# The split of the row maxima on GpSimd, constant rows of minus one, and another order of the attention

**Profile.** How to read it: one execution, slowest core, us unless ns; L and a number is a source line. 1 busy time by engine, 2 the same in 40 slices (tenths; PEclk the granted TensorE clock), 3 DMA queues, 4 the chain that set the end, 5 groups by cost and what they waited for, 6 DMA issues and landing times.

```text
span 96.7 us, 1682 instructions; the slowest of 8 cores (94.5 to 96.7 us)
## 1 busy us (share of the span) xinstructions
PE 84.5 (87%) x507; PEld 40.7 (42%) x507; DVE 71.3 (74%) x279; ACT 48.6 (50%) x118; POOL 38.2 (39%) x88
## 2 busy tenths in 40 slices
PE   4969998698899587959999999999999898999950
PEld 1318856486765222212332332332324535533840
DVE  3865594893768996799599999997005793799991
ACT  4140638650457055212586869888970042084650
POOL 7933508500006940000276965547560039107300
PEclk9999999999999999985999999999999999999999
DMA  0899999200003526777400620610000000000012
GB/s 1 226 127 205 187 252 307 85 10 0 0 0 116 161 67 168 151 146 175 83 7 7 163 86 2 197 32 2 0 0 0 0 0 7 0 0 0 0 37 75
DMA packets 4181, 7.45 MB, mean 77 GB/s; under 512 B 905, under 2 KB 2697, under 8 KB 4172
## 3 DMA queue, kind: packets, MB, share of 16 engines
q1 hardware_dynamic: 4028, 7.14, 30.7%
q10 hardware_dynamic: 144, 0.20, 0.6%
HBM read 6.25 MB, written 1.05 MB: 76 GB/s over the span
## 4 chain that ended last, share of the span: by engine, by line
PE 60%; DVE 21%; ACT 7%; DMA 5%; issue 4%; DVEq 0%
PE psum L594 59%; DMA xs<-in_x 5%; DVE zs L1239 4%; DVE hc L1101 2%; DVE stats L915 2%; DVE mix L1225 2%; DVE hs L1101 2%; ACT q_rows L540 1%; ACT probs L557 1%; ACT k_rows L540 1%; DVE yn L1255 1%; DVE mv L920 1%; ACT log_var L483 1%; DVE ctx_tok L1128 1%; DVE res L1262 1%
## 5 line engine op out<-in xcount | busy, mean ns | idle before, releaser
L557 ACT ACTIVATE probs<-psum 128x512 f32<-128x512 f32 x40 | 21.3, 601 | 8.3 <-PE psum L594 8.2
L459 POOL TENSOR_SCALAR_AFFINE_SELECT probs<-probs 128x256 f32<-128x256 f32 (+1 forms) x40 | 14.4, 362 | 21.1 <-ACT probs L557 19.5
L594 PE MATMUL psum<-still 128*128 128x512 bf16 (+1 forms) x54 | 18.2, 443 | 3.6 <-DVE mx L1101 2.4
L1101 DVE CUSTOM_DVE_ANT_0 hc<-psum,mask_bf 128x512 bf16<-128x512 f32 (+3 forms) x32 | 14.1, 487 | 2.1 <-PE psum L594 2.1
L1101 DVE CUSTOM_DVE_ANT_0 hs<-psum,mask_bf 128x384 bf16<-128x384 f32 (+3 forms) x32 | 14.1, 487 | 0.7 <-PE psum L594 0.7
L594 PE MATMUL psum<-q_st,k_st 128*128 128x384 bf16 (+2 forms) x64 | 13.2, 310 | 0.0
L594 PE MATMUL psum<-probs,vaug 128*18 128x512 f32 (+3 forms) x128 | 11.3, 438 | 0.0
L594 PEld LDWEIGHTS psum<-still 128*128 128x128 bf16 x54 | 5.3, 111 | 11.7 <-issue 4.8
L594 PE MATMUL psum<-experts_sb,x3T 128*128 128x512 f32 (+1 forms) x24 | 8.5, 492 | 0.2 <-ACT x3T L577 0.2
L594 PE MATMUL psum<-k_rows,q_rows 32*128 32x512 bf16 (+3 forms) x64 | 8.6, 308 | 0.1
L483 ACT ACTIVATE log_var<-mv,eps 128x2 f32<-128x2 f32 (+1 forms) x12 | 3.6, 297 | 9.2 <-DVE mv L920 9.1
(11 more groups left out here) (171 smaller groups left out, 143.2 us busy)
## 6 DMA issues: line engine op xcount, KB each, us to landing
q_st<-qD SPq DMA_DIRECT2D x4, 288.0 KB
k_st<-kD SPq DMA_DIRECT2D x12, 96.0 KB
late_sb<-in_late SPq DMA_DIRECT2D x1, 896.0 KB, 13.3
experts_sb<-in_experts SPq DMA_DIRECT2D x1, 516.0 KB, 3.8
pick<-in_picks SPq DMA_DIRECT2D x1, 512.0 KB, 10.8
vectors_sb<-in_vectors SPq DMA_DIRECT2D x1, 388.0 KB, 10.9
kD<-parts SPq DMA_DIRECT2D x3, 128.0 KB
early_sb<-in_early SPq DMA_DIRECT2D x1, 320.0 KB, 8.0
```

The source lines that it names most:

```text
L459: nc.gpsimd.affine_select(diag, diag, pattern=pattern, compare_op=ALU.is_ge, fill=0.0, base=0, channel_multiplier=-1).then_inc(masked, 1)
L557: return nc.scalar.activation(probs[g % 2][k][:], src, ACT.Exp, scale=SCALE)
L594: return nc.tensor.matmul(dst, lhsT, rhs, start=start, stop=stop, **flags)
L1101: last = nc.vector.tensor_tensor_reduce(sums[at % 2][:, i * N + lo:i * N + lo + n], slot[:, i, lo:lo + n], mask_bf[:, N - n:N], 1.0, NEG, ...
```

**Timings so far.**

- time, median of 3: 98.57 us (98.45 to 100.13)
- the profiled execution: time: 98.45 us
- its span on the slowest core: 96.7 us
- granted TensorE clock of the cores, mean: 0.974 to 1.000
- TensorE busy: 84.5 us (87%)
- VectorE busy: 71.3 us (74%)
- ScalarE busy: 48.6 us (50%)
- GpSimd busy: 38.2 us (39%)
- share of TensorE in the chain that ended last: 60%
- share of VectorE in it: 21%

**Computes.**

```python
h = layernorm(x) * (1 + ca) + sa
x = x + ga * linear_attention(h)              # x: (8, 512, 128)
h = layernorm(x) * (1 + cb) + sb
# the second block: 16 heads of 8 channels, causal
scores = einsum('bqhd,bkhd->bhqk', rope_q, rope_k) * D ** -0.5
attn = softmax(where(causal, scores, -inf))   # the row maxima are the shift of this softmax
ctx = einsum('bhqk,bkhd->bqhd', attn, v)
x1 = layernorm(h + ctx @ out_proj_w.T + b) * ln1_w + ln1_b
gates = softmax(x1 @ gate_w.T + gate_b)       # 8 experts, the best 2 are kept
x = x + gb * (layernorm(x1 + sum_of_chosen_experts) * ln2_w + ln2_b)
```

**Modification.** VectorE's two operations that wrote turn are gone; GpSimd makes them, without the negation, between its masks. The constant rows of k_st, 1.0 twice in each 32-bit word before, are -1.0. PATTERN is another string: it has the same 24 fills, 40 score banks, 16 weighted sums and 7 turned shifts, and 12 "y" and 2 "z" in place of 15 and 5.

```diff
-TWO_ONES = 1.0 + 0x3F80 / 2 ** 23
+TWO_MINUS_ONES = -(1.0 + 0xBF80 / 2 ** 23)
-PATTERN = "ffyfyfyefyyfyyfyyfyyefyyfyyssfzsssfzsfzsfzesssfzwfssfsswefsswsfwsefsssfwssfssfswesfwsswescsswssswsswswsswwww"
+PATTERN = "fyyfffeffyfyfefyyyyyyfyysfszszsfsfsefssfsswffessswsfsfsswfsswfesfssfsswessfswssewswscsswsswssswswswwww"
...
 # GpSimd
-                pair_of_ones = k_st[:].rearrange("p h n -> p (h n)").bitcast(F32)
+                minus_ones = k_st[:].rearrange("p h n -> p (h n)").bitcast(F32)
...
-                    nc.gpsimd.memset(pair_of_ones[:, k * half:(k + 1) * half], TWO_ONES).then_inc(pads, 1)
+                    nc.gpsimd.memset(minus_ones[:, k * half:(k + 1) * half], TWO_MINUS_ONES).then_inc(pads, 1)
...
-                for g in range(G):
-                    for k, places in enumerate(SCORES):
-                        if (g, k) == (1, 0):
-                            out_gains()
-                            out_base()
-                        pool.wait_ge(round_read, ROUND[("s", g, k)] + 1)
-                        ...
-                        nc.gpsimd.affine_select(...).then_inc(masked, 1)
+                def shift_parts(e, at):
+                    h, heads = ENDS[e]
+                    n = heads * T
+                    src = mx[:, h:h + heads].rearrange("p h t -> p (h t)")
+                    pool.wait_ge(m_free, at + 1)
+                    nc.gpsimd.tensor_copy(turn[e][:, 0:n], src).then_inc(turn_step, 1)
+                    pool.wait_ge(turn_step, 2 * e + 1)
+                    nc.gpsimd.tensor_tensor(turn[e][:, n:SHIFTS * n], src, turn[e][:, 0:n], ALU.subtract).then_inc(turn_step, 1)
+
+                def causal(g, k):
+                    ...   (the body of the loop above)
+
+                ended = None
+                for kind, g, k in ORDER:
+                    if kind in "fe" and ended is not None:
+                        shift_parts(ended, PLACE[(ENDS[ended][0] + ENDS[ended][1]) // 2 - 1, UNITS - 1])
+                        ended = None
+                    if kind == "s":
+                        causal(g, k)
+                    elif kind == "f" and (g, k) in ENDED_BY:
+                        ended = ENDED_BY[(g, k)]
...
 # VectorE
-                def shift_parts(e, at):
-                    h, heads = ENDS[e]
-                    n = heads * T
-                    src = mx[:, h:h + heads].rearrange("p h t -> p (h t)")
-                    dve.wait_ge(m_free, at + 1)
-                    nc.vector.tensor_scalar(turn[e][:, 0:n], src, -1.0, None, ALU.mult).then_inc(turn_step, 1)
-                    dve.wait_ge(turn_step, 2 * e + 1)
-                    nc.vector.scalar_tensor_tensor(turn[e][:, n:SHIFTS * n], src, -1.0, turn[e][:, 0:n], ALU.mult, ALU.subtract).then_inc(turn_step, 1)
...
                 for kind, g, k in ORDER:
                     if kind == "f":
                         reduce_unit(g, k)
-                        if (g, k) in ENDED_BY:
-                            shift_parts(ENDED_BY[(g, k)], PLACE[(g, k)])
                         if (g, k) == GATED_AFTER:
                             second_gate()
```

More of the change, by code:

```diff
@@ new lines, in causal @@
+                def causal(g, k):
+                    places = SCORES[k]
+                    if (g, k) == (1, 0):
+                        out_gains()
+                        out_base()
+                    pool.wait_ge(round_read, ROUND[("s", g, k)] + 1)
+                    p = probs[g % 2][k]
+                    if len(places) == 1:
+                        diag, pattern = p[:, 0:P], [[1, P]]
+                    else:
+                        step = places[1][2]
+                        diag, pattern = p[:].rearrange("p (s c) -> p s c", c=P)[:, 0::step // P], [[0, 2], [1, P]]
+                    nc.gpsimd.affine_select(diag, diag, pattern=pattern, compare_op=ALU.is_ge, fill=0.0, base=0,
+                                            channel_multiplier=-1).then_inc(masked, 1)
```

**Outcome.** Change in run time: +3.8%.

The changed kernel took 103.54 us (median of 12, 101.75 to 104.65) against 98.68 us (median of 12) for the kernel before. It is slower: ratio 1.038, 95% interval 1.034 to 1.043. That ratio leaves out disturbed runs, in which a die was slower than the other at a lower clock; of the others the medians are 102.2 and 98.5 us.

The account below looks back on a forecast made before the run. VectorE and TensorE, both nearly full, were taken to bound the attention. Gains of 3.0 and 0.5 us, less 1.2 us for the tail and 0.6 us for waits, gave 98.6 - 1.7 = 96.9 us, range 95.3 to 99.0.

Parts of the forecast that it names:

- 0.6 us for waits of the splits behind GpSimd's masks: In GpSimd's queue during the attention, splits wait behind masks: 0.6 us of the gain given back.
- The 3.0 us for taking the splits off VectorE: In the attention, fourteen small operations leave nearly full VectorE: seven pairs worth 2.4 to 4.1 us, taken as 3.0.
- The 0.5 us gained by fewer products of zeros: On TensorE, the order drops six keep-clock products, most of their time hidden behind other waits: 0.5 us gained.
- The 1.2 us given back for a longer tail: At TensorE's end of the attention, two more weighted sums stand behind the last turned shift: 1.2 us given back.
- The rival: TensorE stalls about 1.5 us at turned shifts, second low clock about 1.5 us, VectorE returns 1 us: 100.6 us, chance 0.08.

**Why the prediction was wrong.**

It forecast 96.9 us and a kernel 1.7 us faster. Measured: 103.54 us against 98.68, and 102.2 against 98.5 over undisturbed runs, 3.8% slower. Two causes add up. The main one on a core with the full clock is the place of the splits (the two operations that write each group's maxima as bf16 parts) in GpSimd's queue. They stand behind masks, masks wait for exponentials, and TensorE waits for the split: three waits, 3.3 us in sum, the last one 1.85 us, on a full-clock core. With each split moved ahead of the masks that follow its fill, and nothing else changed, the waits fell to 0.5 us, the end of the attention came 2.5 us earlier, and the kernel took 100.81 us (100.65 undisturbed, 1.6 of the 3.7 us). The second cause is the new order, which with the splits back on VectorE took 101.3 us (101.5 undisturbed): it lengthens the way to the end of the attention by 0.63 us on a full-clock core and lowers TensorE's clock on the slowest core. In the kernel's time it weighs about as much: the changed kernel with the old order put back took 101.3 us, 100.1 over its two undisturbed runs, 2.1 us less. With so few runs the shares of the two causes in the kernel's time are rough.

- "I give back ... 0.6 us for waits of the splits behind GpSimd's masks." This is the first of three steps that failed: the mechanism was named, and its size on a full-clock core was 2.5 us. The reason given, that nearly all turned shifts (the transposes on TensorE that need the splits) stand one or more fills after their maxima, holds for all but the last, which has three score banks and no fill between; and the third and fourth waited too, 1.02 and 0.41 us, since it is masks and not fills that hold a split up. GpSimd's 1.80 us of 3 was read as room; an engine with room still has an order. The Trainium skill, "PSUM — Partial Sum Buffer", section "Engine vs sequencer instructions", calls the queues of ScalarE, VectorE and GpSimd strict FIFO; the trace agrees, with maxima ready at 61.92 us and the split at 64.06 us, right behind the mask that began at 63.22 us.
- The 3.0 us for taking the splits off VectorE. This term missed by as much. The busy time did leave (71.3 to 68.3 us), but the last maxima came only 0.92 us earlier. With the splits ahead of the masks, the move brought them forward by 0.27 us in the old order and 1.10 us in the new one. In the old order TensorE was busy 16.7 of 17 us in the same stretch with the splits on either engine, and VectorE, busy 2.1 us less, waited 1.9 us for fills (the score products that it reduces). Two full engines had been seen, and the sum treated one of them as the limit.
- The 0.5 us gained by fewer products of zeros. The sign was wrong for the slowest core. Fewer before the early fills make a full-clock core faster (nine of them put back cost 0.91 us at the last maxima), but TensorE is then busy 6.5 us instead of 7.7 from 31 to 41 us (core 7 of both, with the full clock and the first maxima at 31.0 and 31.3 us), and the longest low stretches grow: of the windows 31 to 41, 41 to 46 and 46 to 52 us the lowest on any core had a granted clock of 0.50 to 0.52 in the three kernels with the new order and its 12 products, and 0.70 to 0.83 in the three with the old one. Nine products put back raised the lowest core's mean clock from 0.939 to 0.980 and took the time from 100.8 to 99.6 us (100.65 to 99.44 undisturbed). The Trainium skill, "TensorE: Matmul & The Clock Gate", section "HAM oscillation — how this bites in real kernels", describes waits for DMA between groups of products, each of which drops the clock anew. Here the waits are shorter and for maxima, and the trace agrees only in part: from 31 to 44 us TensorE's longest wait in the changed kernel was 1.1 us on cores 1 to 5 and on core 7 alike, and between 41 and 46 us the granted clock was 0.66 or 0.67 on the former and 1.00 on core 7. The kernel before had a low stretch between 31 and 52 us too, on six cores.
- The 1.2 us given back for a longer tail, as two more weighted sums stand behind the last turned shift, was about right: from the last turned shift to the last transposes of the context it is 9.85 us before and 10.80 us in the new order with the splits ahead.
- The rival, stalls at turned shifts plus a second stretch of low clock, comes nearest to what happened: in the profile of the changed kernel one core's low stretch lasted through 41 to 52 us (0.52 and 0.55), and two others had a second one from 64 to 76 us (0.86 on average). It had 100.6 us and a chance of 0.08; its stalls were put at 1.5 us where the waits sum to 3.3 us, and its relief by VectorE at 1 us fits the 0.92 us measured.

The sum by measured parts: full-clock cores 2.6 us slower (95.1 to 97.7 us), of a total of 3.7 us between undisturbed medians (98.5 to 102.2 us); the remaining 1.1 us goes with the clock of the slowest core (0.972 to 0.949). With the splits ahead of the masks in the new order full-clock cores were 0.5 us faster than before (94.6 us), all that was left of the forecast gain, and the kernel was still 2.1 us slower (100.65 against 98.56 us, undisturbed), with the slowest core's clock at 0.939. The split between order and clock is less sure than the cost of the queue, since which core gets the low clock changes from run to run, and the two experiments around it have intervals of several per cent.

**What to carry to other kernels.**

When work moves to an idler engine, write down what stands before it in that engine's queue and what each of those waits for; the latency to its consumer counts, not its duration. If a stretch has two full engines, taking work from one moves the end only when the order lets the other use it. Work that looks idle may hold the clock: count what TensorE does in the stretch before judging keep-clock products by their own time.

**What the runs showed of the hardware.**

Two small dependent operations cost nearly the same on GpSimd as on VectorE: 0.19 and 0.20 us for 128x8 elements against 0.17 and 0.17 us. And the low clock is not a function of the program alone: with the same instructions, the mean clock of the eight cores in one profile of the changed kernel ran from 0.950 to 1.000 and their spans from 97.3 to 102.1 us.
